# Five first parts in flight, tile loads ahead of the last store's landing, and the attention maxima subtracted as three bf16 parts

### What is the reference?

```python
logits = einsum('bqhf,bkhf->bhqk', q, k) / sqrt(DH)      # 16 heads of 8; 64 keys
logits = logits + 0.1 * einsum('bqhn,bkhn->bhqk', qb, kb)  # block 0, self attention
attn = softmax(logits, axis=-1)                            # three narrow attentions of this form
out = einsum('bhqk,bkhf->bqhf', attn, v)
...
e = argmax(x @ Wr + br)                                    # block 0: one expert of 8 per token
x = x + gate * (relu(layernorm(x) @ W1[e] + b1[e]) @ W2[e] + b2[e])
...
g = top2(softmax(x @ Wr + br))                             # block 1: all 4 experts computed, two kept
y = sum_e g[e] * (gelu(x @ W1[e] + b1[e]) @ W2[e] + b2[e])
```

### What was edited?

Five first parts may be in flight, and four second parts as before. The fifth slot's buffers share memory with `late`, which holds the setup's data at the start and later the weights that the wide cross attention and the last expert layer use; those are loaded (step `late`) when the fifth slot's last first part is through, and TensorE waits for them ahead of the first `w_q`. GpSimd's steps wait for the copies out of the setup's data. The buckets are cleared from a tile of 512 columns in place of 2048, and the second half's clearing is issued after the ScalarE steps of five units. A tile's result goes to `txT`, so that the next tile's load waits for the result and not for the store's landing; ScalarE waits for the landing before it writes `txT` again. The maxima are split on VectorE into a bf16 part, a second bf16 part of the rest, and what then remains; the three are transposed together and subtracted by one bf16 matmul over 24 rows in place of an f32 matmul over 8. All order strings and the bank string are new.

```diff
 UNITS = B * S // UT
-SLOTS = 4
+SLOTS = 5
+B_SLOTS = 4
 TSLOTS = 2
...
 BUCKET = E0 * CAP + TILES * P
-CLEAR = max(f for f in range(1, E1 * F + 1) if BUCKET // P * D % f == 0)
+CLEAR = max(f for f in range(1, F + 1) if BUCKET // P * D % f == 0)
 DK = 64
...
        *norm_steps(L_O6), ("store", 0)],
+    l=[("late", 0)],
 )
 TAKES_PART = dict(
-    sp="load ctx save t_load t_store store",
+    sp="load ctx save t_load t_store store late",
     pe="xT proj projv hash hashT scores maxT scoresT shift pv headsT out m_hidden m_out route rank gateT t_x t_hidden "
...
 def jobs():
-    units = [("a", n) for n in range(UNITS)] + [("b", n) for n in range(UNITS)]
-    yield from (Job(kind, n, k % SLOTS, k // SLOTS) for k, (kind, n) in enumerate(units))
+    at = (UNITS % SLOTS) % min(B_SLOTS, SLOTS)
+    units = [("a", n, n % SLOTS) for n in range(UNITS)] + [("l", 0, SLOTS - 1)]
+    units += [("b", n, (at + n) % min(B_SLOTS, SLOTS)) for n in range(UNITS)]
+    turn = [0] * SLOTS
+    for kind, n, slot in units:
+        yield Job(kind, n, slot, turn[slot])
+        turn[slot] += 1
     yield from (Job("t", n, SLOTS + n % TSLOTS, n // TSLOTS) for n in range(HALVES * TILES))
     yield from (Job("h", n, SLOTS + TSLOTS, n) for n in range(HALVES))
 ORDER = dict(
...
         e_r = sb("e_r", [P, E0])
-        ww = [sb(f"ww{n}", [P, H * DK]) for n in "qkv"]
-        wwo = sb("wwo", [P, NCH, P])
-        g_w1, g_w2 = sb("g_w1", [P, E1, F]), sb("g_w2", [P, FC, E1, P])
+        late = sb("late", [P, 8192])
+        ww = [late[:, 1024 * k:1024 * (k + 1)] for k in range(3)]
+        wwo = late[:, 3072:4096].rearrange("p (c d) -> p c d", c=NCH)
+        g_w1 = late[:, 4096:6144].rearrange("p (e f) -> p e f", e=E1)
+        g_w2 = late[:, 6144:8192].rearrange("p (c e d) -> p c e d", c=FC, e=E1)
         g_b2, g_r = sb("g_b2", [E1, P]), sb("g_r", [P, E1])
...
         tmask = sb("tmask", [P, TU])
-        minus = sb("minus", [P, TU, S])
+        minus = sb("minus", [P, TU, S], BF16)
         before, ones = sb("before", [P, P], BF16), sb("ones", [P, P], BF16)
...
-        xa, xb, xn = (slots(n, [P, TU, D]) for n in ("xa", "xb", "xn"))
+        def big_slots(name, shape, at):
+            own = [sb(f"{name}{u}", shape)[:] for u in range(SLOTS - 1)]
+            size = 1
+            for k in shape[1:]:
+                size *= k
+            last_one = late[:, at:at + size]
+            if len(shape) > 2:
+                dims = "abc"[:len(shape) - 1]
+                last_one = last_one.rearrange(f"p ({' '.join(dims)}) -> p {' '.join(dims)}", **dict(zip(dims, shape[1:])))
+            return own + [last_one]
+        xa, xb, xn = (big_slots(n, [P, TU, D], 6144 + 256 * k) for k, n in enumerate(("xa", "xb", "xn")))
         attn, yg = xn, xn
-        xT, qT, kT = (slots(n, [P, UT]) for n in ("xT", "qT", "kT"))
+        xT, qT, kT = (big_slots(n, [P, UT], 6912 + 256 * k) for k, n in enumerate(("xT", "qT", "kT")))
         aT = xT
-        vz = slots("vz", [P, TU, H, DH + 1])
-        smax = slots("smax", [P, P])
-        rden = slots("rden", [P, TU * H])
+        vz = big_slots("vz", [P, TU, H, DH + 1], 7680)
+        smax = big_slots("smax", [P, P], 7968)
+        rden = big_slots("rden", [P, TU * H], 8096)
+        split = [x.bitcast(BF16).rearrange("p (k j x) -> p k j x", k=2, j=4) for x in rden]
         stats, mv = slots("stats", [P, TU, 6]), slots("mv", [P, TU, 2])
...
-        big = slots("big", [P, 6144])
+        big = big_slots("big", [P, 6144], 0)
...
         hb = part(4096, 6144, "p (t f) -> p t f", t=TU)
-        spread = part(4096, 4608, "p (i t) -> p i t", i=QUAD)
+        spread = [t[:, 4096:4352].bitcast(BF16).rearrange("p (i t) -> p i t", i=QUAD) for t in big]
         mT = [t[:, 4608:4736] for t in big]
...
         tx, txT, th = tslots("tx", [P, D]), tslots("txT", [P, P]), tslots("th", [P, FC, P])
+        ty = txT
         tw1, tw2 = tslots("tw1", [P, F]), tslots("tw2", [P, FC, P])
...
         e_b1 = wwo[0:E0, 4:8, :].rearrange("p a b -> p (a b)")
-        cleared = g_w1[:].rearrange("p e f -> p (e f)")
+        cleared = tw1[SLOTS][:]
...
             (wq[1][:], A["wq1"]), (wk[1][:], A["wk1"]), (wv[1][:], A["wv1"]), (e_r[:], A["e_r"]),
+            (wq[2][:], A["wq2"]), (wk[2][:], A["wk2"]), (wv[2][:], A["wv2"]), (g_r[:], A["g_r"]), (g_b2[:], A["g_b2"]),
         ]
         loads_b = [
-            (wq[2][:], A["wq2"]), (wk[2][:], A["wk2"]), (wv[2][:], A["wv2"]),
             (ww[0][:], A["wwq"]), (ww[1][:], A["wwk"]), (ww[2][:], A["wwv"]),
             (wwo[:], A["wwo"].rearrange("(c p) d -> p c d", p=P)),
-            (g_r[:], A["g_r"]), (g_w1[:], A["g_w1"].rearrange("e d f -> d e f")), (g_b2[:], A["g_b2"]),
+            (g_w1[:], A["g_w1"].rearrange("e d f -> d e f")),
         ] + [(g_w2[:, c, :, :], A["g_w2"][:, c * P:(c + 1) * P, :].rearrange("e p d -> p e d"))
...
-            def weights_of_b():
-                sp.wait_ge(sem["setup_pe"], 4)
-                sp.wait_ge(sem["bias_dup"], 32)
-                sp.wait_ge(sem["b1_out"], 16)
-                for h in range(HALVES):
-                    sp.wait_ge(sem["cleared", h], 16)
-                for dst, src in loads_b:
-                    sp.dma_start(dst, src).then_inc(sem["weights_b"], 16)
             def step(at, s, i, job):
                 u, n = at.u, at.n
+                if s == "late":
+                    before = BEFORE[u, at.turn]
+                    at.wait_ge("placed", 0, None, before)
+                    sp.wait_ge(sem["saved", u], 16 * earlier(job, "a"))
+                    sp.wait_ge(sem["scattered", u], 16 * TU * earlier(job, "a"))
+                    for dst, src in loads_b:
+                        sp.dma_start(dst, src).then_inc(sem["weights_b"], 16)
                 if s == "load":
...
                         sp.wait_ge(sem["b1_out"], 16)
+                        for x in range(HALVES):
+                            sp.wait_ge(sem["cleared", x], 16)
                     before = BEFORE.get((u, at.turn))
                     if before:
-                        sp.wait_ge(sem["out_done", u], 16 * at.turn)
+                        at.wait_ge("ty", 0, None, before)
                     of = sp.value_load(t_of[0:1, h, k:k + 1], min_val=0, max_val=E0 - 1)
...
                     row = sp.value_load(t_row[0:1, h, k:k + 1], min_val=h * BUCKET, max_val=(h + 1) * BUCKET - P)
-                    sp.dma_start(bucket[bass.ds(row, P)], tx[u][:]).then_inc(sem["out_done", u], 16)
+                    sp.dma_start(bucket[bass.ds(row, P)], ty[u][:]).then_inc(sem["out_done", u], 16)
...
                     later_weights()
-                if (s, i, job) == FIRST_B["sp"]:
-                    weights_of_b()
                 step(At(sp, sem, place, s, i, job), s, i, job)
...
             pool.wait_ge(sem["setup_v"], 14)
+            pool.wait_ge(sem["setup_pe"], 4)
+            pool.wait_ge(sem["bias_dup"], 32)
+            pool.wait_ge(sem["b1_out"], 16)
...
             activate(tabT[:, 0:127], bank(1)[0:H, 0:127], ACT.Copy).then_inc(sem["setup_act"], 1)
-            for h in range(HALVES):
+            def clear(h):
                 rows_of = bucket[h * BUCKET:(h + 1) * BUCKET].rearrange("(p t) d -> p (t d)", p=P)
...
                    .then_inc(sem["cleared", h], 16)
+            clear(0)
...
                     at.wait_ge("tx_ps")
+                    if at.turn:
+                        act.wait_ge(sem["out_done", u], 16 * at.turn)
                     done(activate(txT[u][:], here[:, 0:P], ACT.Identity, scale=col("lnf_g"), bias=col("lnf_b")), "tx")
...
             for at, (s, i, job) in enumerate(STEPS_OF["act"]):
+                if at == len(OWN["act"]["a"]) * SLOTS:
+                    clear(1)
                 if s != "g_hidden" and at and STEPS_OF["act"][at - 1][0] == "g_hidden":
...
             for t in range(TU):
-                m = dve.tensor_reduce(tmask[:, t:t + 1], ident[:].rearrange("p (j x i) -> p x j i", x=8, i=QUAD)[:, t],
+                m = dve.tensor_reduce(tmask[:, t:t + 1], ident[:].rearrange("p (x t i) -> p t x i", t=TU, i=QUAD)[:, t],
                                       AX.XY, ALU.add)
...
                         sc = with_bias
-                    done(dve.tensor_reduce(smax[u][:].rearrange("p (j x) -> p j x", j=4)[:, :, 0:8], sc, AX.X, ALU.max),
-                         "smax")
+                    top, rest, least = (smax[u][:].rearrange("p (j x) -> p j x", j=4)[:, :, 8 * k:8 * (k + 1)] for k in range(3))
+                    follow(u, dve.tensor_reduce(top, sc, AX.X, ALU.max))
+                    follow(u, dve.tensor_copy(split[u][:, 0], top))
+                    dve.tensor_tensor(rest, top, split[u][:, 0], ALU.subtract)
+                    follow(u, dve.tensor_tensor(split[u][:, 1], top, split[u][:, 0], ALU.subtract))
+                    done(dve.tensor_tensor(least, rest, split[u][:, 1], ALU.subtract), "smax")
                 if s == "pv":
...
                     at.wait_ge("ty_ps")
```

(108 more changed lines are left out.)

43 lines of the change are left out of this document (removed).

### What does the profiler show before the change?

How to read it: one execution, slowest core, us unless ns; L and a number is a source line. 1 busy time by engine, 2 the same in 40 slices (tenths; PEclk the granted TensorE clock), 3 DMA queues, 4 the chain that set the end, 5 groups by cost and what they waited for, 6 DMA issues and landing times.

```text
span 3465.0 us, 115403 instructions
## 1 busy us (share of the span) xinstructions
PE 2985.1 (86%) x50121; PEld 2348.3 (68%) x50121; DVE 2337.4 (67%) x5925; ACT 1503.5 (43%) x3306; POOL 912.5 (26%) x734
## 2 busy tenths in 40 slices
PE   4787888877778778887888889999999999999997
PEld 3665666655556666665677777777777777777776
DVE  5367666676755566667754555777877777778775
ACT  2233333333333333343344444555555555555553
POOL 3134333333322223334311111221222122212210
PEclk9878978787888788888888889999999999999998
DMA  9300000000121221102122221000000000000000
GB/s 359 132 14 14 12 16 12 15 15 12 53 60 49 62 65 54 55 22 70 43 71 68 81 76 42 11 11 14 14 10 12 14 14 10 12 14 14 10 10 6
DMA packets 160668, 142.96 MB, mean 41 GB/s; under 512 B 24941, under 2 KB 141680, under 8 KB 160168
## 3 DMA queue, kind: packets, MB, share of 16 engines
q1 hardware_dynamic: 150920, 88.51, 9.1%
q10 hardware_dynamic: 5152, 38.67, 2.7%
q0 software_dynamic: 4096, 8.40, 0.8%
HBM read 78.75 MB, written 56.57 MB: 39 GB/s over the span
## 4 chain that ended last, share of the span: by engine, by line
PE 53%; DVE 23%; SPq 6%; DMA 6%; issue 5%; ACT 4%; POOL 1%; ACTq 1%; DVEq 0%; POOLq 0%
PE ps L1417 7%; PE ps L1262 5%; PE ps L1362 5%; DMA tb<-in_e_b 3%; PE ps L1408 3%; PE ps L1367 3%; DVE smax L1061 3%; PE ps L1344 3%; PE ps L1382 3%; PE ps L1246 2%; PE ps L1224 2%; PE ps L1286 2%; PE ps L1171 2%; DVE big L1064 2%; DVE smax L926 2%
## 5 line engine op out<-in xcount | busy, mean ns | idle before, releaser
L649 POOL TENSOR_TENSOR big<-kT,qmask 128x1024 f32<-128x1024 f32 x96 | 181.9, 1895 | 698.9 <-ACT kT L723 554.2
L1262 PEld LDWEIGHTS ps<-vz,big 64*64 64x64 f32 x12288 | 228.1, 157 | 60.5 <-issue 58.1
L1417 PE MATMUL ps<-xT,g_w 128*128 128x256 f32 x1024 | 263.6, 408 | 0.6 <-ACT big L771 0.3
L1262 PE MATMUL ps<-vz,big 64*64 64x9 f32 x12288 | 237.3, 214 | 17.5 <-issue 9.1
L1433 PE MATMUL ps<-g_w,big 128*128 128x128 f32 x2048 | 239.9, 278 | 0.0
L1417 PEld LDWEIGHTS ps<-xT,g_w 128*128 128x128 f32 x1024 | 202.6, 205 | 50.9 <-issue 19.2
L1433 PEld LDWEIGHTS ps<-g_w,big 128*128 128x128 f32 x2048 | 233.8, 194 | 4.0 <-issue 0.2
L747 ACT ACTIVATE big<-ps 128x1024 f32<-128x1024 f32 x192 | 185.9, 1022 | 98.1 <-PE ps L1246 98.0
L789 ACT ACTIVATE big<-ps,cols 128x256 f32<-128x256 f32 x512 | 208.6, 476 | 17.4 <-PE ps L1417 13.8
L663 POOL TENSOR_TENSOR big<-big,dmask 128x512 f32<-128x512 f32 x96 | 99.9, 1041 | 362.7 <-ACT big L742 362.7
L879 DVE SCALAR_TENSOR_TENSOR rstd<-mv,rstd 128x2 f32<-128x2 f32 x320 | 83.2, 260 | 161.5 <-ACT rstd L706 156.0
(11 more groups left out here) (239 smaller groups left out, 7232.8 us busy)
## 6 DMA issues: line engine op xcount, KB each, us to landing
tw<-in_e_w SPq DMA_DIRECT2D x156, 256.0 KB, 3.0
bucket<-g_w ACTq DMA_DIRECT2D x2, 18880.0 KB, 78.4
tx<-bucket SPq DMA_DIRECT2D x78, 64.0 KB, 1.8
tb<-in_e_b SPq DMA_DIRECT2D x78, 64.0 KB, 3.2
bucket<-tx SPq DMA_DIRECT2D x78, 64.0 KB, 1.6
xb<-in_x SPq DMA_DIRECT2D x32, 128.0 KB
big<-in_ctxT SPq DMA_DIRECT2D x32, 128.0 KB, 2.2
x_kept<-xa SPq DMA_DIRECT2D x32, 128.0 KB, 1.8
```

The lines of the kernel that those rows point to most:

```text
L649: done(pool.tensor_tensor(kexp[u], kT[u][:].unsqueeze(1).broadcast_to((P, QUAD, UT)), mask, ALU.mult), "kexp")
L1262: m = mm(bank(b + bb)[S * h:S * (h + 1), f], probs[u][r, t, S * (2 * c + h):S * (2 * c + h + 1)], vz[u][r, t, 2 * c + h, :], start=True, s ...
L1417: m = mm(bank(b)[:, UT * (c % 2):UT * (c % 2 + 1)], g_w1[:, e, P * f:P * (f + 1)], xT[u][:], start=True, stop=True)
```

### How long did it take before?

| what | before |
|---|---|
| median of three runs | 3468.72 us |
| profiled execution: time, span | 3466.7 us, 3465.0 us |
| granted TensorE clock, mean of the span | 0.891 |
| TensorE busy | 2985.1 us (86%) |
| VectorE busy | 2337.4 us (67%) |
| ScalarE busy | 1503.5 us (43%) |
| GpSimd busy | 912.5 us (26%) |
| chain that ended last: TensorE, VectorE, DMA | 53%, 23%, 6% |
| store of a tile (`bucket<-tx`), issue to landing | 1.6 us, 78 times |
| clearing of the buckets, issue to landing | 78.4 us, 2 of 18880 KB |

### What was expected?

TensorE was taken to set the pace up to about 2120 us without filling the time, and nearly fill it after. Subtraction 80, tile loads 60 and fifth unit 80 us: 3469 - 220, about 3250 us, between 3160 and 3360 us.

### Faster or slower?

Run time went down by 4.4%.

The changed kernel takes 3313.95 us (median of four runs, 3309.76 to 3320.68); the ratio to the kernel before is 0.956, with a 95% interval of 0.952 to 0.960. The kernel before took 3471.16 us beside it, so the change is worth 157 us. The profiled execution took 3320.68 us and its span is 3318.9 us.

What follows compares the result with a forecast made beforehand.

Steps and rivals of the forecast that it cites:

- The 60 us for the tile loads: Tile loads not waiting for the store's landing: at least 1.6 us earlier for each of 78 tiles, 60 us gained.
- The 80 us for a fifth unit: Fifth unit in flight fills gaps: 80 us of some 230 us idle that are neither start nor tile loads.
- The 80 us for the bf16 subtraction: Subtraction of the maxima in 96 attentions: about 95 us less TensorE, against 78 us more VectorE; 80 us net gain.
- this risk: Engines' new order fits worse than the old; part of the slower case near 3510 us, slower by over 1% 0.04.
- From 2120 us on only less TensorE work helps: Stretch from 2120 us on: TensorE busy 1185 of 1220 us, so only less TensorE work helps there.
- Nothing for the clearing and for GpSimd's later start: Second clearing (29 us on ScalarE's queue) put later, GpSimd waiting for the setup's copies: no gain or loss counted.
- The rival that the smaller pieces block the queue twice: Clearing's smaller pieces block ScalarE's queue twice, some 60 us; part of ending near 3510 us, slower by over 1% 0.04.

### Why was the prediction partly right: the tile loads and the order, not the subtraction?

The forecast was 3250 us, 220 us less than before, between 3160 and 3360 us; the kernel came to 3314 us, 157 us less. The direction and the range held, but the sum was made of three terms that fared differently. The 60 us for the tile loads measured 81. The 80 us for a fifth unit can't be told from the new orders within the 76 us that are left. The 80 us for the bf16 subtraction were not there. That the time fell inside the range is in part luck: the order strings, which fix whose step each engine takes next, had no term, and the same five-unit kernel with other strings took 159 us more.

**The main cause is the tile loads that no longer wait for the last store's landing, in an order that can use them.** With only that wait put back, the changed kernel took 3395 us, 81 us more. In it, the queue that issues loads stood 119 us for landings, ahead of 74 of the 78 tiles, and the stretch from the first tile to the last was 1171 us long in place of 1091. TensorE waited 76 us for loads in place of 22, and the same TensorE instructions were busy 34 us longer, at a mean clock of 0.87 against 0.94 between 1550 and 2120 us. The forecast counted 60 us, under half of the 134 us that TensorE stood waiting for loads before, with at least the 1.6 us of a landing for each of 78 tiles, as though the order did not matter. In the old order only 32 loads waited for a landing. There the early loads shortened the tiles by 32 us (1247 to 1215 us, between two kernels that differ in the loads and in the clearing). All else in the change, with the loads still behind the landing, had already brought TensorE's waits from 134 to 76 us.

**The fifth unit was counted at 80 us for gaps that it fills; what it gave apart from the orders is not shown.** Between two kernels whose orders came from one scheduler, five units took 3473 us and four took 3522, but their strings differ as well. In the changed kernel itself the first tile starts no earlier than before (897 us against 887). The first 16 units, which the first tile needs, have 32 attentions in their first parts; by 900 us 37 had reached their last product in place of 34, so more work of later units was done ahead. TensorE was busy for 635 of the 800 us in which first parts run alone, before for 649. With the f32 subtraction put back, which gives each attention its old work, it was busy for 666, so with five units and the new orders some gaps were filled.

**The new orders are the rest, and they can't be told from the fifth unit in the changed kernel.** Of the 157 us, 81 are the loads in this order and about 76 are all else. The same five-unit kernel with other order strings took 3473 us, 159 us more. The prediction named this risk only for the slower side and gave it no term. It had no term either for what goes with a higher clock: with the f32 subtraction put back, the changed kernel has as many TensorE instructions as the kernel before and took 3313 us, and they were busy 75 us less at a mean granted clock of 0.913 against 0.891.

**The step that failed is the net gain of 80 us from the bf16 subtraction.** It counted TensorE's work as time. Of the 126 us it wanted 95 to go, with a quarter left; 45 were left. But with the f32 subtraction put back the changed kernel took 3313 us, the same. In the old order the bf16 subtraction alone made the kernel 0.6% slower, 3489 us against 3468. The forecast had seen the price: four more VectorE operations of about 202 ns, 78 us in all, and 1 us more from the scores to the subtraction. It took only 15 us off for them, laying them on an engine with time to spare, and there it erred. With that subtraction alone the four operations measured 184 to 330 ns, 97 us in all. They lie between the scores and the subtraction, about 1 us in each attention, and TensorE waits for them: its waits for the maxima were 95 us with the bf16 subtraction and 40 without it in the old order, and 52 and 18 us in the new one. In the new order that is 34 of the 61 us that TensorE's busy time fell by; what took the rest is not shown.

**"From 2120 us on only less TensorE work helps" was not borne out.** The busy share there was 97%, and the forecast took a third of the subtraction's saving from this stretch, about 0.7 us a unit by the times measured (24.6 us for 22 attentions before, 8.9 us for 21 after). In the old order, with the bf16 subtraction alone, the time from the last tile's start to the end stayed at 1344 us. The chain of waits of the kernel before, at the same step of two units with 22 units between them (start, us, what):

```profile
2172.07 4.53 PE ps L1417 x20
...
3262.16 4.53 PE ps L1417 x20
```

and of the changed kernel, at another step, with 20 units between:

```profile
2197.37 3.77 PE ps L1448 x32
...
3193.72 3.79 PE ps L1448 x32
```

That is 49.55 us a unit before (1090.09 / 22) and 49.82 us after (996.35 / 20). TensorE had less to do in each unit, and the unit took no less; with the f32 subtraction put back into the changed kernel it took 49.83 us. So the subtraction on TensorE does not set this pace in either order. What does is not shown by a run. VectorE went from 78% to 84% busy there, and the chain that ended last lies on VectorE for 30% of the span in place of 23%, on ScalarE for 11% in place of 4%.

**Nothing for the clearing and for GpSimd's later start was about right, as two effects that offset each other at the start.** The second clearing no longer holds ScalarE's queue for 29 us. In the old order with the later clearing, the early loads and the bf16 subtraction, GpSimd masked its first keys at 32.0 us in place of 50.2, and the first tile came 15 us earlier. In the changed kernel GpSimd begins this at 52.4 us, after a wait of 33.5 us for a copy of the setup's data. The rival that the smaller pieces block the queue twice did not come to pass: both issues took about 0.6 us.

What stays open is how the 76 us divide between the fifth unit and the strings in the changed kernel itself. The 49 us between five units and four come from a pair of kernels that are both slower than it.

### What carries over to other kernels?

A wait in an issuing queue costs what stands right behind it: find which loads wait for a store's landing and how many of them, before giving a price per landing. Giving the result a buffer other than the one that the next load fills takes the landing off the loop for one more wait at the next writer of that buffer. Work taken from an engine that was 97% busy saved nothing here, where its price was paid in the chain that feeds it. Where each engine runs a fixed order, the order has to be priced as a part of the change: here other strings alone cost 159 us.

### What did the runs show that was not expected?

Small VectorE operations grew longer with no change to them. The first of three operations on two elements of a partition, in the kernel before:

```profile
L879 DVE SCALAR_TENSOR_TENSOR rstd<-mv,rstd 128x2 f32<-128x2 f32 x320 | 83.2, 260 | 161.5 <-ACT rstd L706 156.0
```

and in the changed kernel, with some lines of its timeline in the second parts:

```profile
L915 DVE SCALAR_TENSOR_TENSOR rstd<-mv,rstd 128x2 f32<-128x2 f32 x320 | 135.4, 423 | 92.4 <-ACT rstd L737 90.5
```

```profile
2528.29 2.34 POOL L678 TENSOR_TENSOR big<-qT,qmask 128x1024 f32<-128x1024 f32 x1
2528.80 1.85 DVE L915 SCALAR_TENSOR_TENSOR rstd<-mv,rstd 128x2 f32<-128x2 f32 x1
2530.59 1.26 POOL L694 TENSOR_TENSOR big<-big,xn 128x512 f32<-128x512 f32 x1
2530.68 1.19 DVE L916 SCALAR_TENSOR_TENSOR rstd<-rstd 128x2 f32<-128x2 f32 x1
2531.91 0.16 DVE L917 SCALAR_TENSOR_TENSOR rstd<-rstd 128x2 f32<-128x2 f32 x1
```

The median is 164 ns in both kernels; the mean rose by 163 ns, 52 us in all. The operation that began inside GpSimd's began at 2528.80 and ended at 2530.65, with GpSimd's at 2530.63; the next one met GpSimd's next in the same way, and the third took 0.16 us. In the changed kernel 93 of the 320 took over 250 ns, and 92 of them began during a GpSimd instruction and ended within 0.1 us of its end; before, these were 38 and 37. The Trainium skill, SBUF — State Buffer, section "SBUF: two separate sides", says that VectorE and GpSimd share a pair of ports that is locked for a whole instruction, and that a VectorE operation with two inputs in SBUF can be held so by a GpSimd operation that reads SBUF; these lines agree. Which operations meet changes with the order of the engines: the mean is 246 ns with the bf16 subtraction alone in the old order, 273 ns with five units and the scheduler's strings, 423 ns in the changed kernel. So part of VectorE's higher busy share is waiting.

An issue of 18880 KB on ScalarE's queue took 0.6 us, also in pieces a quarter as long (the queue's packets went from 5152 to 20512). It was a second one right behind the first that stood 29 us: with the old pieces and the second issue moved to 216.8 us, in the old order, both took about 0.6 us as well.
